# Last output projection: four of eight blocks as fp32 products of a scaled operand, its weights in two experts' places, the sum of squares placed among the products

### Which function is being tuned?

```python
x = x + attention(layernorm(x), ctx)              # 32 heads over 2048 rows
# Mamba2 stage, INTER = 8192 in 8 groups of 1024
yg    = y * silu(gate)
rstd  = rsqrt(mean(square(yg per group)) + eps)
x     = x + ((yg * rstd) * norm_w) @ out_proj_w.T
# experts: 8 of 512 x 512, the top two of each row, averaged
x     = x + mean_top2(relu(x @ W_e[e] + b_e[e]))
```

### What was edited?

The last group's weights are loaded as soon as the previous loads are issued, into the places of experts 1 and 2 (`we[:, 1:3]`); experts 1 and 2 are loaded into `wo`, and their rounded parts go where the last projection's weights were. Of the last group only blocks 0 to 3 are split into three products. Blocks 4 to 7 are multiplied in fp32: the operand is `yg` scaled by `norm_w` in fp32 (`xs`), the weights are as loaded. GpSimd makes both weight remainders that are left. The last group's gate waits for each half's `silu` by itself. The sum over partitions stands between the second and third fp32 product. Three expert remainders on VectorE move to other places.

```diff
-        e_high = [(wex_h, weg_h, weo_h, wel_h)[p // 2][:, p % 2] for p in range(NE)]
+        e_high = [(wex_h, weg_h, weo_h, we_l[:, 1:3])[p // 2][:, p % 2] for p in range(NE)]
+        wo_v7 = we[:, 1:3].rearrange("p e k n -> p (e k) n")
+        wo_l7 = we_l[:, 1:3].rearrange("p e k n -> p (e k) n")
+        # raw(e), low(e): experts 1 and 2 in wo's place, the others as before
...
             reload(NG - 2, rows=False)
-            reload(NG - 1, last=True)
+            sp.dma_start(wo_v7, d["wout"][NG - 1]).then_inc(ld_wo7, 16)
+            sp.wait_ge(o_psum, NG - 1)
             for e in range(1, SLOTS):
                 load_expert(e, ld_we12)
...
             group(NG - 1, last=True)              # GpSimd
-            weights_low(NG - 1, 1)
+            for q in range(2):
+                last_weights_low(q)
...
+            def last_weights_high(q):             # ScalarE
+                act.wait_ge(ld_wo7, 16)
+                act.wait_ge(o_psum, NG - 1)
+                act.activation(wo_h[:, 2 * q:2 * q + 2], wo_v7[:, 2 * q:2 * q + 2], ACT.Copy).then_inc(woh_ready, 1)
...
-                        last = act.activation(yw_h[:, b], yg[:, b], ACT.Copy, scale=cpar[:, b, 6:7])
+                        last = act.activation(xs[:, b] if last_group and h else yw_h[:, b], yg[:, b], ACT.Copy,
+                                              scale=cpar[:, b, 6:7])
...
                     act.activation(ps[:, 2 + h, :], ps[:, 2 + h, :], ACT.Silu).then_inc(sg_done, 1)
-                    if h == 0:
+                    if last:
+                        last_weights_high(h)
+                    elif h == 0:
                         weights_high(g, (0,))
-                weights_high(g, (1, 2, 3))
+                if not last:
+                    weights_high(g, (1, 2, 3))
...
-                dve.wait_ge(sg_done, g * 2 + 2)   # gated
                 for h in range(2):
+                    dve.wait_ge(sg_done, g * 2 + (h + 1 if last else 2))
...
                 times_dt(g, (0,))                 # VectorE, group
-                if last:
-                    expert_low(0)
...
                     group_variance(g - 1)
+                    if last:
+                        expert_low(0, (0,))
                     add_group(g - 1)
...
-            gated(NG - 1)
-            operand_low(NG - 1)
-            for q in (2, 3):
-                weights_low(NG - 1, q)
+            gated(NG - 1, last=True)
+            operand_low(NG - 1, (0,))
+            expert_low(0, (1,))
             sum_squares(NG - 1)
             group_variance(NG - 1)
+            expert_low(1, (0,))
             add_group(NG - 1)
             dve.wait_ge(o_added, NG)
             layer_norm(2)
-            expert_low(1)
             dve.wait_ge(x_parts, 1)
             dve.tensor_tensor(x_l, ps[:, 6, :].rearrange("p (k n) -> p k n", k=KC), x_h,
                               ALU.subtract).then_inc(x_parts, 1)
+            expert_low(1, (1,))
             take_transposed(2, 6)
...
+            def last_out_proj():                  # TensorE
+                g = NG - 1
+                pe.wait_ge(o_added, g)
+                pe.wait_ge(ywh_ready, g * 2 + 1)
+                for b in range(HB):
+                    if b % 2 == 0:
+                        pe.wait_ge(woh_ready, g * 4 + b // 2 + 1)
+                    pe.matmul(ps[:, 6, :], yw_h[:, b], wo_h[:, b], start=b == 0, stop=False)
+                for b in range(HB):
+                    if b % 2 == 0:
+                        pe.wait_ge(wol_ready, g * 4 + b // 2 + 1)
+                    pe.matmul(ps[:, 6, :], yw_h[:, b], wo_l7[:, b], start=False, stop=False)
+                pe.wait_ge(ywl_ready, g * 2 + 1)
+                for b in range(HB):
+                    pe.matmul(ps[:, 6, :], yw_l[:, b], wo_h[:, b], start=False, stop=False)
+                pe.wait_ge(ywh_ready, g * 2 + 2)
+                for b in range(HB, GB):
+                    if b == GB - 2:
+                        sum_over_partitions(g)
+                    last = pe.matmul(ps[:, 6, :], xs[:, b], wo_v7[:, b], start=False, stop=b == GB - 1)
+                last.then_inc(o_psum, 1)
...
             keep_warm(13, 0)
-            out_proj(NG - 1, last_group=True)
-            sum_over_partitions(NG - 1)
+            last_out_proj()
```

More of the change, by code:

```diff
@@ L162, in build, with raw, low @@
         weo_h = wo_h[:, :, :].rearrange("p (s k) n -> p s k n", s=2)
-        wel_h = wo_l[:, :, :].rearrange("p (s k) n -> p s k n", s=2)
-        e_high = [(wex_h, weg_h, weo_h, wel_h)[p // 2][:, p % 2] for p in range(NE)]
+        e_high = [(wex_h, weg_h, weo_h, we_l[:, 1:3])[p // 2][:, p % 2] for p in range(NE)]
+        wo_v7 = we[:, 1:3].rearrange("p e k n -> p (e k) n")
+        wo_l7 = we_l[:, 1:3].rearrange("p e k n -> p (e k) n")
+        moved = wo[:, :].rearrange("p (s k n) -> p s k n", s=2, k=KC)
+        moved_l = wo_l[:, :, :].rearrange("p (s k) n -> p s k n", s=2)
+        def raw(e):
+            return moved[:, e - 1] if e in (1, 2) else we[:, e]
+        def low(e):
+            return moved_l[:, e - 1] if e in (1, 2) else we_l[:, e]
         wc_v = wo[:, :].rearrange("p (b k f) -> p b k f", b=GB, k=KC)
@@ L224, in build @@
         ld_we, ld_we0, ld_we12 = sem("ld_we"), sem("ld_we0"), sem("ld_we12")
-        be_high, be_ready, wol_last = sem("be_high"), sem("be_ready"), sem("wol_last")
+        be_high, be_ready, ld_wo7 = map(sem, ["be_high", "be_ready", "ld_wo7"])
         cs_stored, ld_cs0, ld_cs, cst_psum = map(sem, ["cs_stored", "ld_cs0", "ld_cs", "cst_psum"])
@@ L322, in load_expert @@
             def load_expert(e, done):
-                sp.dma_start(we[:, e], d["we"][e]).then_inc(done, 16)
+                sp.dma_start(raw(e), d["we"][e]).then_inc(done, 16)
             sp.wait_ge(v_psum, 4)
@@ L347, in _, with reload @@
             sp.dma_start(wo_v, d["wout"][0]).then_inc(ld_wo, 16)
[L349 to L353, removed]
+            def reload(g, first=False, rows=True):
+                sp.wait_ge(proj_psum, g * 2 + 6)
+                sp.dma_start(wx[:], d["wx"][bass.ds(g + 1, 1)].rearrange("o p b k f -> (o p) b k f")
+                             ).then_inc(ld_wx, 16)
                 if not first:
@@ L357, in reload @@
                                  ).then_inc(ld_wo, 16)
-                if rows and not last:
+                if rows:
                     sp.wait_ge(differences, g * 4 + 8)
                     load_cs(g + 2)
[L361 to L364, removed]
+                sp.wait_ge(gate_psum, g * 2 + 2)
+                sp.dma_start(wg[:], d["wg"][bass.ds(g + 1, 1)].rearrange("o p b k f -> (o p) b k f")
+                             ).then_inc(ld_wg, 16)
             reload(0, first=True)
@@ L439, in weights_low, with last_weights_low @@
                                    wo_h[:, 2 * q:2 * q + 2], ALU.subtract).then_inc(wol_ready, 1)
+            def last_weights_low(q):
+                pool.wait_ge(woh_ready, (NG - 1) * 4 + q + 1)
+                pool.tensor_tensor(wo_l7[:, 2 * q:2 * q + 2], wo_v7[:, 2 * q:2 * q + 2],
+                                   wo_h[:, 2 * q:2 * q + 2], ALU.subtract).then_inc(wol_ready, 1)
             def group_rstd(g):
@@ L458, in group @@
                     group_rstd(g - 1)
-                weights_low(g, 0)
+                if not last:
+                    weights_low(g, 0)
             pool.wait_ge(cs_step, 2)
@@ L575, in weights_high, with operand_high @@
                                    ACT.Copy).then_inc(woh_ready, 1)
-            def operand_high(g):
+            def operand_high(g, last_group=False):
                 act.wait_ge(cpar_set, g + 1)
@@ L604, in expert_high @@
                 for h in range(2):
-                    act.activation(e_high[p][:, 2 * h:2 * h + 2], we[:, e, 2 * h:2 * h + 2],
+                    act.activation(e_high[p][:, 2 * h:2 * h + 2], raw(e)[:, 2 * h:2 * h + 2],
                                    ACT.Copy).then_inc(weh_ready, 1)
@@ L637, in _ @@
             group(NG - 1, last=True)
-            operand_high(NG - 1)
+            operand_high(NG - 1, last_group=True)
             square(NG - 1)
@@ L827, in masked_cb, with gated @@
                                       tri.unsqueeze(1).to_broadcast([P, 4, P]), ALU.mult).then_inc(cb_ready, 1)
-            def gated(g, first=False):
+            def gated(g, first=False, last=False):
                 dve.wait_ge(xd_ready, g + 1)
@@ L848, in sum_squares, with operand_low @@
                 dve.tensor_reduce(sqs[:], sq, AX.X, ALU.add).then_inc(sqs_ready, 1)
-            def operand_low(g):
-                for h in range(2):
+            def operand_low(g, hs=(0, 1)):
+                for h in hs:
                     dve.wait_ge(ywh_ready, g * 2 + h + 1)
@@ L857, in operand_low @@
                     last.then_inc(ywl_ready, 1)
[L859 to L863, removed]
             def expert_low(p, hs=(0, 1)):
@@ L869, in expert_low @@
                     dve.wait_ge(weh_ready, p * 2 + h + 1)
```

(10 more changed lines are left out.)

### What does the profiler show before the change?

One profiled execution on the slowest core, in us unless ns is written; L12 is line 12 of the kernel. 1 busy time (PEld: TensorE's weight loads), 2 busy tenths in 40 slices (PEclk: granted clock), 3 DMA queues, 4 the chain that ended last, 5 costly groups with the idle time before them and its releaser, 6 DMA issues.

```text
span 386.0 us, 7845 instructions
## 1 busy us (share of the span) xinstructions
PE 375.9 (97%) x2673; PEld 273.6 (71%) x2673; DVE 291.0 (75%) x586; ACT 280.4 (73%) x491; POOL 141.2 (37%) x108
## 2 busy tenths in 40 slices
PE   8999999999999999998999999999999999999996
PEld 3758433323222249997999898999989999775785
DVE  0659788888896236896885879688687876988995
ACT  1241577888878814769978999798897969999822
POOL 0700100000000000066774977578595766661000
PEclk9999999999999999999999999999999999999999
DMA  7913697985430000799897896969979685460000
GB/s 234 416 36 70 115 360 262 279 290 134 136 116 3 2 0 2 239 432 404 309 394 301 305 397 231 396 221 384 351 255 387 238 318 218 151 284 0 0 2 27
DMA packets 12020, 83.90 MB, mean 217 GB/s; under 512 B 2672, under 2 KB 3824, under 8 KB 6112
## 3 DMA queue, kind: packets, MB, share of 16 engines
q1 hardware_dynamic: 11904, 83.54, 59.9%
q10 hardware_dynamic: 96, 0.10, 0.1%
HBM read 79.37 MB, written 0.33 MB: 206 GB/s over the span
## 4 chain that ended last, share of the span: by engine, by line
PE 81%; DVE 7%; ACT 6%; DMA 4%; issue 2%; POOL 0%; SPq 0%; POOLq 0%; ACTq 0%; DVEq 0%
PE ps L1271 27%; PE ps L1299 9%; PE ps L1074 8%; PE ps L1063 8%; PE ps L1040 7%; PE ps L1394 6%; PE ps L1004 4%; PE ps L996 3%; PE ps L1352 3%; DMA wo<-in_wout 2%; DVE arena_b L809 2%; PE ps L1336 2%; DMA arena_a<-in_ctx 1%; ACT wo_high L574 1%; ACT arena_b L550 1%
## 5 line engine op out<-in xcount | busy, mean ns | idle before, releaser
L721 DVE TENSOR_REDUCE small<-ps 128x1 f32<-128x1024 f32 x64 | 75.5, 1220 | 12.8 <-PE ps L1040 11.9
L438 POOL TENSOR_TENSOR wo_low<-wo,wo_high 128x1024 fp32r<-128x1024 f32 x30 | 71.0, 2389 | 29.9 <-DVE yw_low L855 15.7
L525 ACT ACTIVATE arena_a<-ps 128x512 f32<-128x512 f32 x128 | 67.3, 602 | 14.4 <-PE ps L1063 14.0
L1271 PE MATMUL ps<-xT,wg 128*128 128x128 f32 x576 | 67.1, 275 | 0.0
L1271 PEld LDWEIGHTS ps<-xT,wg 128*128 128x128 f32 x576 | 65.7, 192 | 0.0
L1271 PE MATMUL ps<-xT,wx 128*128 128x128 f32 x512 | 59.2, 276 | 0.0
L1271 PEld LDWEIGHTS ps<-xT,wx 128*128 128x128 f32 x512 | 57.8, 192 | 1.2 <-issue 1.2
L809 DVE SCALAR_TENSOR_TENSOR arena_b<-ps,cpar,arena_b 128x127 f32<-128x127 f32 (+2 forms) x168 | 44.3, 341 | 3.1 <-ACT arena_b L550 3.1
L574 ACT ACTIVATE wo_high<-wo 128x1024 fp32r<-128x1024 f32 x32 | 31.9, 1046 | 13.8 <-DMA wo<-in_wout 13.8
L432 POOL TENSOR_TENSOR arena_b<-arena_b,cscol 128x512 f32<-128x512 f32 x32 | 32.3, 1042 | 23.4 <-DMA arena_b<-cs_rows 23.4
L1063 PE MATMUL ps<-arena_b 98*128 98x512 bf16 x128 | 40.0, 382 | 0.2
(11 more groups left out here) (160 smaller groups left out, 613.9 us busy)
## 6 DMA issues: line engine op xcount, KB each, us to landing
wx<-in_wx SPq DMA_DIRECT2D x8, 2048.0 KB, 7.7
wg<-in_wg SPq DMA_DIRECT2D x8, 2048.0 KB, 8.7
wo<-in_wout SPq DMA_DIRECT2D x8, 2048.0 KB, 7.8
we<-in_we SPq DMA_DIRECT2D x8, 1024.0 KB, 10.2
arena_b<-cs_rows SPq DMA_DIRECT2D x8, 1024.0 KB, 8.3
arena_a<-in_ctx SPq DMA_DIRECT2D x2, 1024.0 KB, 12.5
wg<-in_wbc SPq DMA_DIRECT2D x1, 2048.0 KB, 12.4
wo<-in_wbc SPq DMA_DIRECT2D x1, 2048.0 KB, 9.0
```

The source lines that it names most:

```text
L438: pool.tensor_tensor(wo_l[:, 2 * q:2 * q + 2], wo_v[:, 2 * q:2 * q + 2], wo_h[:, 2 * q:2 * q + 2], ALU.subtract).then_inc(wol_ready, 1)
L525: act.activation(pb[:, b % 8], ps[:, score_bank(s, b), :], ACT.Exp, scale=SCALE).then_inc(probs, 1)
L721: dve.tensor_reduce(mx[:, c:c + 1], ps[:, 2 * (c % 2):2 * (c % 2) + 2, :], AX.XY, ALU.max).then_inc(row_maxed, 1)
L1271: last = pe.matmul(ps[:, banks + b // HB, P * (b % HB):P * (b % HB) + P], w[:, b, k], xT[:, k], start=k == 0, stop=k == KC - 1)
```

### How fast was the old version?

| | |
|---|---|
| median of 3 runs | 387.56 us (387.41 to 388.6) |
| profiled execution, its own time | 388.01 us |
| profiled execution, span | 386.0 us |
| granted TensorE clock | 1.00 |
| PE busy, share of the span | 375.9 us (97%) |
| DVE, ACT, POOL busy | 291.0, 280.4, 141.2 us |
| last load of `wo`: issue; first split of it (ACT L574) | 332.70; 340.49 us |
| gated output of the last group, first and last VectorE piece starts | 343.47; 345.51 us |
| first expert's remainders (DVE L870, two halves) | from 334.95, 4.08 us |
| second expert's remainders (DVE L870, two halves) | from 357.14, 2.35 us |
| high part of x (ACT L648) | 357.97, 0.60 us |
| first expert's products (PE L1394) start; second expert's | 358.87; 362.92 us |
| last expert's part added (DVE L958) | 383.43, 0.43 us |

### Faster or slower?

About level: a run takes 0.48% less time than it did.

The changed kernel takes 386.07 us (median of six runs, 385.66 to 386.16) against 388.3 us of the kernel before in the same runs (387.41 to 388.6): ratio on record 0.9952, 95% interval 0.9938 to 0.9967, that is 1.3 to 2.4 us less (the two medians alone give 0.9943, inside the interval). The profiled execution took 385.94 us with a span of 383.9 us, at a granted clock of 1.00; PE busy 376.1 us (98%), DVE 286.4, ACT 278.2, POOL 140.2 us.

A forecast was written before the change was run, and what follows sets the result against it. The tail's end was taken as set by a chain across engines from gated output to experts, TensorE deciding after the sum of squares. Gains of 1.3 + 0.4 = 1.7 us gave 385.9 us, range 385.0 to 387.3.

The forecast's parts named there:

- The main cause: Tail: the sum of squares no longer waits behind VectorE's weight remainders, and the low part of x comes directly; 1.7 us.
- Sum of squares no longer behind the remainders: Last projection: squares end near 349.2 and their sum near 350.5, where the sum followed at 351.62 before.
- Four fp32 products of 0.9 us: Last projection on TensorE: the other four blocks, 2.75 us before, become four fp32 products, 3.5 us, ending near 352.7.
- The addition 1.4 us earlier: End of the last projection: the addition moves from 354.12 to 352.7; the transposes behind it gain 1.3 us.
- The operand: ScalarE's high operand parts: start when the first gated half is there, about 0.7 us earlier than 345.42.
- Biases and warm products behind the projection: TensorE behind the addition: these hold the transposes to a gain of 1.3 us; ScalarE gains about 1.1 to 1.3 us.
- A stall of 0.4 us at the low part of x: First expert: loses this stall, as the low part, at 359.41 behind the second expert's remainder before, comes directly.
- Loading the weights long before: Last projection: with early weights, halved splits and dropped remainders, the operand can start with its first gated half, about 0.7 us earlier.
- The move of a first-expert remainder to ahead of the gate: VectorE just ahead of the last gate: may cost part of the operand's gain of about 0.7 us.
- The strongest way to slower: Remainders slowed by GpSimd's subtractions delay gate and addition by 1 us each, fp32 weight loads don't hide: 388.5 us; slower 0.06.

### Why was the prediction right, and where it was not?

Forecast were 385.9 us and faster; measured were 386.07 us and a ratio of 0.9952. **The main cause** is the one named: the last projection's addition no longer waits for a sum of squares that stood behind VectorE's weight remainders, and the low part of x no longer waits behind an expert's. From the start of the second half of the last group's gate products (the second gate half) to the last addition of the experts the changed kernel takes 43.83 us where the kernel before took 45.12 and 45.05 in two traces. With all eight blocks put back to three products, and the sum behind them, it took 44.61 us, 0.78 us of this; with the second expert's remainders alone moved in the kernel before it took 44.58 instead of 45.05, the other 0.5 us.

- *Sum of squares no longer behind the remainders, reduced at 350.5, 12.2 us behind the second gate half.* Right: 12.21 us (349.75 less 337.54), 14.52 us before. The reduction waits for ScalarE's squares alone. Before, the low operand (2.71 us) and two weight remainders (2.35 us) of VectorE stood ahead of it.
- *Four fp32 products of 0.9 us cost 0.75 us more than the twelve that they replace, and the addition still gains.* Right: 0.86 us each, 0.93 us for four fp32r ones, so 3.44 against 2.79 us, 0.65 us more. (Four of 0.9 us are 3.6 us; the forecast wrote 3.5, and its end at 352.7 fits the 14.6/16 us that it divided.) The Trainium skill, "FP8 and Floating Point Precision", section "TensorE Precision Notes", says that true fp32 goes through the array in four passes; the trace comes near, 0.86 to 0.23 us, 3.7 times. But the fp32 half alone gains nothing: with the sum behind the last product the kernel took 387.77 us, beside 387.62 us of the kernel before.
- *The addition 1.4 us earlier, and of it 1.3 us passed on to the experts.* This is the term that was mis-sized. Counted from the second gate half, the addition came 0.73 us earlier (15.08 for 15.81 us), half of what was forecast. The operand did come 0.69 us earlier there, as said, but TensorE didn't take it up: the 13 warm products behind the group's own held its first product to 8.20 us behind the second gate half (8.48 before), where the forecast let it start as soon as the operand was there, at 7.69 us. That is 0.5 of the 0.7 us that are missing; no run took warm products out.
- *Biases and warm products behind the projection would keep back 0.1 us, and ScalarE's splits some more.* Not so: normalized x, its high part and the first expert all came the same 0.7 us earlier as the addition.
- *A stall of 0.4 us at the low part of x.* Right, 0.5 us.
- *Loading the weights long before.* Without weight for the time: with the load issued after the previous projection the stretch was 43.83 us, the same to the hundredth. The first split then waited 1.05 us, but ScalarE waited for the gate anyway.
- *The move of a first-expert remainder to ahead of the gate may cost part.* It did not: with all remainders back in their old places the addition came 0.10 us later, not earlier.

So the mechanism behind the gate gives 1.2 to 1.3 us, where 1.7 us was forecast, and that 385.9 fell so near to 386.07 us is partly luck. The forecast was counted from 387.56 us, while the kernel before had 388.3 us in the six runs. And the 2.06 us between the first two profiled executions hold a part that no step had: 1.16 us in the last group ahead of its gate, where the kernel before had waited for ScalarE, whose weights had landed 8.78 us after their issue. In a second trace of the kernel before they landed after 8.07 us, TensorE's wait was 0.18 instead of 0.96 us, and the stretch from the projection to the first gate products 13.56 instead of 14.33 us. So most of it is the scatter of a load. About 0.3 us remains open: three executions with the old loading had 13.52 to 14.33 us there, with landings after 8.04 to 8.78 us, five with the new one 13.16 to 13.23 us, with landings after 7.56 to 7.75 us. The traces show that the stretch follows the landing, and not why that was earlier in these five. The measured interval, 1.3 to 2.4 us, reaches just down to what the mechanism gives.

The strongest way to slower, remainders slowed by GpSimd, did not come: where a remainder and GpSimd met in the changed kernel's last stage, it was GpSimd's scale that was late (1.46 for 0.55 us), and it was done 0.2 us ahead of the addition.

### What carries over to other kernels?

When an addition needs both a product and a scale, look at which releases it: here the scale did, so slower products (fp32 in one piece for three split ones) were worth it because they took work off VectorE, which reduces the squares that the scale is made from, and only with the scale's sum placed among them. An earlier operand is worth what its reader can take up; look at what stands ahead of it in that engine's queue, warm products included. To size a change in the tail, count from a common point close ahead of it, in more than one trace: here a load's landing far ahead moved the end by almost as much as the change, 1.16 beside 1.24 us.

### What was not expected of the hardware?

GpSimd's operation on one column per partition (the scale) takes 0.55 us, and 1.46 us where a 128x1024 remainder of VectorE started 0.15 us ahead of it: in the changed kernel at 350.96 beside a remainder at 350.81, and so in the kernel with the sum behind the last product, where it lies on the path: the addition there starts at 354.45, 0.44 us after VectorE is done with the remainder. With the remainders in their old places, none beside it, the scale took 0.55 us. The Trainium skill, "SBUF — State Buffer", section "Who interferes with whom", says that a VectorE instruction with two SBUF inputs and a GpSimd one that reads SBUF exclude each other for the whole instruction, the first to issue holding it. The trace agrees: the scale is done 0.39 us behind the remainder's end (352.42 for 352.03). In the other direction, the first expert's two remainders took 4.08 us in the kernel before, beside a GpSimd multiplication at 335.21, and 2.35 us is what two took with GpSimd idle.

The same load of 2 MB, issued at the same place of the program, landed between 7.56 and 8.78 us after its issue in eight traces, by the start of the split that waited for it. Over the four groups ahead of it the same traces show 7.50 to 9.76 us.
